# Head masking on ScalarE, loops unrolled, and the token-shifted x laid down by DMA pieces, in a two-part transformer kernel

### What is the reference?

```python
# first half, per head (hs = 8)
attn = einsum('bhtd,bhsd->bhts', q, k) * hs ** -0.5          # causal, plus 4 future scores per row
sm = softmax(where(mask, attn, -inf)); new_x = sm_causal @ v + sm_future @ v_future
x = x + new_x @ W_proj.T; x = x + gelu(layernorm(x) @ W_ff1) @ W_ff2; x = layernorm(x0 + x)

# second half
def shift_tokens(t):
    a, s = split(t, 2, -1)
    s = pad(s, ((0, 0), (1, 0), (0, 0)))[:, :-1]
    return concatenate([a, s], -1)
for i in range(6):
    x = attn_layer(shift_tokens(x), ...) + x    # qkv, l2norm, rotary, local attention, Wo
    x = ffn_layer(shift_tokens(x), ...) + x     # layernorm, gated gelu
x = layernorm(x0 + x)
```

### What does the change do?

1. First half, attention: the products that pick out a head leave GpSimd and become ScalarE copies with a scale column, issued after the second unit of each pair. A unit's transposes wait for the exps of one head at a time.
2. The hardware loops (Fori) of the first half and of the closing LayerNorm become Python loops, with fixed addresses (one of them is shown below; the others differ in the same way).
3. Second half: the mask is added to the scores by eight small matmuls (64 rows, 32 columns) in place of two full ones; the sums of squares (head_sums) 0 and 2 and one cosine product move in the order.
4. The shifted copy of x for a coming round is made by four DMAs per round on the SP queue, in place of two ScalarE copies. The second shifted copy in a round (shift_again) stays on ScalarE.

```diff
-        pool_qm, pool_vm = sig("a_pool_qm", APAIRS), sig("a_pool_vm", 4)
-        pe_s, dve_rmax, dve_nmax, act_exp = sig("a_pe_s", NU), sig("a_dve_rmax", NU), sig("a_dve_nmax", NU), sig("a_act_exp", NU)
+        act_qm, pool_vm = sig("a_act_qm", APAIRS), sig("a_pool_vm", 4)
...
                 pe.wait_ge(tr_kept.handle, tr_kept.at(0, NB))
-                with pe.Fori(0, NB // 2) as i:
+                for i in range(NB // 2):
...
             @block.gpsimd
             def _(pool):
-                with pool.Fori(0, NB) as b:
-                    for p in range(APAIRS):
-                        if p % 2 == 0:
-                            i = p // 2
-                            pool.wait_ge(pe_pv.handle, pe_pv.at(b, UP * (p + 2) - NU))
-                            pool.sem_inc(pool_seen, 1)
-                            nc.gpsimd.tensor_tensor(vm[:, i, :, :], v[:, bass.ds(b * T, T)].rearrange("p (t c) -> p t c", c=P),
-                                                    rowmask[:, i, :].unsqueeze(1).broadcast_to([P, NT, P]), ALU.mult)\
-                                .then_inc(pool_vm.handle, 1)
-                        pool.wait_ge(pe_s.handle, pe_s.at(b, UP * (p - 1)))
+                for b in range(NB):
+                    for p in range(0, APAIRS, 2):
+                        i = p // 2
+                        pool.wait_ge(pe_pv.handle, pe_pv.at(b, UP * (p + 2) - NU))
                         pool.sem_inc(pool_seen, 1)
-                        for k, hd in enumerate(heads(p)):
-                            ins = nc.gpsimd.tensor_tensor(qm[:, p % 2, k, :], qT[:, bass.ds(b * T, T)],
-                                                          headcol[:, hd:hd + 1].broadcast_to([P, T]), ALU.mult)
-                        ins.then_inc(pool_qm.handle, 1)
+                        nc.gpsimd.tensor_tensor(vm[:, i, :, :], v[:, b * T:b * T + T].rearrange("p (t c) -> p t c", c=P),
+                                                rowmask[:, i, :].unsqueeze(1).broadcast_to([P, NT, P]), ALU.mult)\
+                            .then_inc(pool_vm.handle, 1)
...
                 def scores(b, u):
                     p, ts = units[u]
-                    pe.wait_ge(act_exp.handle, act_exp.at(b, u - 1))
-                    pe.wait_ge(pool_qm.handle, pool_qm.at(b, p + 1))
+                    pe.wait_ge(act_exp.handle, act_exp.at(b, 2 * (u - 1)))
+                    pe.wait_ge(act_qm.handle, act_qm.at(b, p + 1))
...
 
                 def turn(b, u):
                     p, ts = units[u]
-                    pe.wait_ge(act_exp.handle, act_exp.at(b, u + 1))
                     pe.wait_ge(dve_pT.handle, dve_pT.at(b, u))
                     for k in range(2):
+                        pe.wait_ge(act_exp.handle, act_exp.at(b, 2 * u + k + 1))
                         for s in range(length(ts) // P):
                             mm = nc.tensor.transpose(ps_t[:, k, s * P:(s + 1) * P],
...
+                def one_head(b, p):
+                    act.wait_ge(pe_s.handle, pe_s.at(b, UP * (p - 1)))
+                    for k, hd in enumerate(heads(p)):
+                        ins = nc.scalar.activation(qm[:, p % 2, k, :], qT[:, part(b, T)], ACT.Copy,
+                                                   scale=headcol[:, hd:hd + 1])
+                    ins.then_inc(act_qm.handle, 1)
+
                 def units_of(b, first):
+                    if first:
+                        one_head(b, 0)
                     for u, (p, ts) in enumerate(units):
                         if u == 0:
                             act.wait_ge(dve_sums.handle, dve_sums.at(b, 0))
...
                                 ins = nc.scalar.activation(probs[:, u % 2, k, at:at + n], ps_s[:, u % 2, k, at:at + n],
                                                            ACT.Exp, bias=nmax[:, t, hd:hd + 1],
                                                            accum_out=csum[:, t, hd:hd + 1])
-                        ins.then_inc(act_exp.handle, 1)
+                            ins.then_inc(act_exp.handle, 1)
+                        if u % UP == 1 and p + 1 < APAIRS:
+                            one_head(b, p + 1)
+                        elif u % UP == 1 and b + 1 < NB:
+                            one_head(b + 1, 0)
...
                     dve.wait_ge(dve_fsum.handle, dve_fsum.at(b, 1))
-                    dve.wait_ge(act_exp.handle, act_exp.at(b, NU))
+                    dve.wait_ge(act_exp.handle, act_exp.at(b, 2 * NU))
...
-        act_xs, pool_xs = sig("act_xs", 3), sig("pool_xs", 1)
+        xs_in = [sig("xs_in%d" % n, 16 * 4) for n in range(2)]
+        act_xs, pool_xs = sig("act_xs", 1), sig("pool_xs", 1)
...
+                def shift(r):
+                    if r >= 2:
+                        sp.wait_ge(pe_vw.handle, pe_vw.at(r - 1, 0))
+                        sp.wait_ge(pool_xs.handle, pool_xs.at(r - 2, 1))
+                    if r >= NB:
+                        sp.wait_ge(dve_ff.handle, dve_ff.at(r - NB + 1, 0))
+                    for n in range(4):
+                        rows, late = slice(32 * n, 32 * n + 32), n // 2
+                        sp.dma_start(xs[rows, r % 2, late:], xT[rows, batch_at(r, T - late)])\
+                            .then_inc(xs_in[r % 2].handle, 16)
+
                 def swaps(r):
 
                     for j in range(NQ):
                         s = j % RING
+                        if j == 2 and 0 < r < ROUNDS - 1:
+                            shift(r + 1)
                         sp.wait_ge(act_raw.handle, act_raw.at(r, 2 * j + 2))
                         sp.wait_ge(pool_qk.handle, pool_qk.at(r, before(j)))
                         for n in range(4):
...
                                 .then_inc(swapped[s].handle, 16)
 
                 def front():
+                    sp.wait_ge(c_ok, 6)
+                    shift(0)
+                    shift(1)
...
                 def low_part(r):
-                    pool.wait_ge(act_xs.handle, act_xs.at(r, 3))
+                    pool.wait_ge(act_xs.handle, act_xs.at(r, 1))
...
                         for k in range(2):
-                            nc.tensor.matmul(ps_a[:, 0, k, :], ident16[:], smask[:], start=True, stop=False,
-                                             skip_group_check=True)
+                            half = slice(64 * k, 64 * k + 64)
+                            for w in range(4):
+                                pick = 64 * k + 32 * min(w, 1)
+                                nc.tensor.matmul(ps_a[32 * w:32 * w + 32, 0, k, :], ident16[half, pick:pick + 32],
+                                                 smask[half, :], start=True, stop=False, skip_group_check=True)
                     c = 2 * g + a
                     for t in range(NT):
...
                     scores(r, 1, 0)
                     scores(r, 1, 1)
-                    pe.wait_ge(dve_ff.handle, dve_ff.at(r, 0))
-                    head_sums(rn, 0)
                     chunks(4, 6)
                     turn(r, 0)
                     scores(r, 2, 0)
                     scores(r, 2, 1)
                     chunks(6, 8)
                     values(r, 0)
+                    pe.wait_ge(dve_ff.handle, dve_ff.at(r, 0))
+                    head_sums(rn, 0)
                     head_sums(rn, 1)
                     chunks(8, 10)
                     turn(r, 1)
...
                     scores(r, 3, 1)
                     chunks(10, 12)
                     values(r, 1)
-                    head_sums(rn, 2)
                     chunks(12, 14)
                     turn(r, 2)
                     chunks(14, NC)
+                    head_sums(rn, 2)
                     values(r, 2)
                     turn(r, 3)
                     head_sums(rn, 3)
...
                     nc.scalar.activation(dst[0:64, :], xT[0:64, batch_at(r)], ACT.Copy).then_inc(done.handle, 1)
                     nc.scalar.activation(dst[64:P, 1:T], xT[64:P, batch_at(r, T - 1)], ACT.Copy).then_inc(done.handle, 1)
...
-                def shift(r):
-                    if r >= 2:
-                        act.wait_ge(pe_vw.handle, pe_vw.at(r - 1, 0))
-                    if r >= NB:
-                        act.wait_ge(dve_ff.handle, dve_ff.at(r - NB + 1, 0))
-                    shifted(xs[:, r % 2, :], r, act_xs)
-
                 def high_part(r):
-                    act.wait_ge(act_xs.handle, act_xs.at(r, 2))
+                    act.wait_ge(xs_in[r % 2].handle, xs_in[r % 2].at(r // 2, 16 * 4))
                     act.wait_ge(pe_qk.handle, pe_qk.at(r, 0))
                     nc.scalar.activation(xs_hi[:], xs[:, r % 2, :], ACT.Copy).then_inc(act_xs.handle, 1)
...
                     if rn + 1 < ROUNDS:
-                        shift(rn + 1)
                         high_part(rn + 1)
...
                     differences(r, 0)
-                    cos(2, 4)
+                    cos(2, 3)
                     totals(r, 0)
+                    cos(3, 4)
                     maxima(r, 1)
...
```

(26 more changed lines are left out.)

### What does the profiler show before the change?

How to read it: one execution, slowest core, us unless ns; L and a number is a source line. 1 busy time by engine, 2 the same in 40 slices (tenths; PEclk the granted TensorE clock), 3 DMA queues, 4 the chain that set the end, 5 groups by cost and what they waited for, 6 DMA issues and landing times. The chain is left out here.

```text
span 2322.7 us, 67575 instructions
## 1 busy us (share of the span) xinstructions
PE 2017.6 (87%) x28560; PEld 1107.5 (48%) x28656; DVE 1361.5 (59%) x1922; ACT 1378.1 (59%) x2392; POOL 1277.5 (55%) x628
## 2 busy tenths in 40 slices
PE   7888888675799999989999998999999998999986
PEld 5555555332344454444554445544445544445442
DVE  1277777642556656565566555565655665566652
ACT  3344444334566666667666667666667666676643
POOL 0122222206566875668755687666777658676540
PEclk9899999886899999999999999999999999999998
DMA  1000000005222333223332232322323323233201
GB/s 46 0 2 1 1 1 1 1 0 164 50 54 74 83 93 74 51 71 96 71 84 50 72 92 65 84 65 65 92 56 84 93 54 86 53 78 75 64 12 37
DMA packets 48632, 133.41 MB, mean 57 GB/s; under 512 B 15268, under 2 KB 18640, under 8 KB 46416
## 3 DMA queue, kind: packets, MB, share of 16 engines
q1 hardware_dynamic: 48336, 129.15, 22.5%
HBM read 26.34 MB, written 2.10 MB: 12 GB/s over the span
## 5 line engine op out<-in xcount | busy, mean ns | idle before, releaser
L885 POOL TENSOR_TENSOR part<-part,rot 128x1024 f32<-128x1024 f32 x192 | 456.5, 2378 | 366.1 <-DMA part<-raw 366.1
L892 POOL TENSOR_TENSOR qk<-part,qk 128x1024 f32<-128x1024 f32 x192 | 457.0, 2380 | 9.6
L984 PE MATMUL ps_b<-wvo,xs 128*32 128x512 f32 x3072 | 383.9, 602 | 13.3 <-ACT vw L1260 9.2
L1398 DVE TENSOR_TENSOR qk<-ps_a,rot 128x512 f32<-128x512 f32 x384 | 262.9, 690 | 192.7 <-ACT raw L1238 132.6
L1238 ACT ACTIVATE raw<-ps_a 128x512 f32<-128x512 f32 x384 | 226.0, 589 | 209.6 <-PE ps_a L950 206.2
L1260 ACT ACTIVATE vw<-ps_b 128x512 f32<-128x512 f32 x384 | 223.8, 595 | 170.2 <-PE ps_b L984 169.7
L898 POOL TENSOR_TENSOR prob<-prob,sinv 128x1024 f32<-128x1024 f32 x96 | 183.9, 1915 | 180.4 <-DVE sinv L1446 180.1
L1241 ACT ACTIVATE sqr<-raw 128x512 f32<-128x512 f32 x384 | 242.3, 631 | 36.7 <-ACT raw L1238 1.5
L455 ACT ACTIVATE a_probs<-a_bank,a_nmax 128x128 f32<-128x128 f32 (+3 forms) x256 | 132.2, 525 | 176.2 <-DVE a_nmax L479 176.1
L1050 PE MATMUL ps_o<-vw,probT 128*32 128x128 f32 x5952 | 195.4, 279 | 32.0 <-ACT probT L1270 28.9
L950 PE MATMUL ps_a<-xs_hi,wqk_hi 128*128 128x512 f32 x384 | 176.4, 459 | 35.5 <-POOL wqk_lo L866 22.4
(11 more groups left out here) (179 smaller groups left out, 3413.7 us busy)
## 6 DMA issues: line engine op xcount, KB each, us to landing
part<-raw SPq DMA_DIRECT2D x768, 128.0 KB, 2.3
w_load<-in_b_wqk SPq DMA_DIRECT2D x6, 1024.0 KB, 5.1
rot<-in_b_rot SPq DMA_DIRECT2D x6, 1024.0 KB, 4.8
w_load<-in_b_wvT SPq DMA_DIRECT2D x6, 512.0 KB, 3.7
w_load<-in_b_wo SPq DMA_DIRECT2D x6, 512.0 KB, 4.6
w<-in_b_w SPq DMA_DIRECT2D x6, 342.0 KB, 2.9
w<-in_b_w SPq DMA_DIRECT2D x6, 171.0 KB
a_up<-in_x SPq DMA_DIRECT2D x1, 1024.0 KB, 4.8
```

Of the source, the lines that this page charges most:

```text
L885: nc.gpsimd.tensor_tensor(part[:, s, :, :], part[:, s, :, :], rot[:, side, 1:2, :].broadcast_to([P, 2, T]), ALU.mult).then_inc(pool_sin.ha ...
L892: nc.gpsimd.tensor_tensor(qk[:, c:c + 2, WIN:], part[:, s, :, :], qk[:, c:c + 2, WIN:], ALU.add)\
L984: mm = nc.tensor.matmul(ps_b[32 * j:32 * j + 32, w % 2, :], xs[:, r % 2, w * WIN:(w + 1) * WIN], wvo[:, j, :, :].rearrange("p g n -> p (g ...
L1398: nc.vector.tensor_tensor(qk[:, ORDER[i], WIN:], ps_a[:, 1, i % 2, :], rot[:, side, 0, :], ALU.mult)\
```

### How long did it take before?

| | us |
|---|---|
| median of 3 runs | 2331.81 (2328.58 to 2332.75) |
| the profiled execution | 2324.56 |
| its span | 2322.7 |
| busy PE, PEld | 2017.6 (87%), 1107.5 (48%) |
| busy DVE, ACT, POOL | 1361.5 (59%), 1378.1 (59%), 1277.5 (55%) |
| first half's attention stage | about 110 to 420 us of the span |
| the 24 rounds | about 530 to 2290 us of the span |

### Did it help?

The kernel now needs 2.8% less time.

The changed kernel took 2267.5 us, median of 4 runs (2253.89 to 2273.89), against 2330.19 us for the kernel before on the same chip: a ratio of 0.9724 with a 95% interval of 0.9677 to 0.9772. Its profiled execution took 2269.82 us, with a span of 2268.0 us, which is 54.7 us less than the span of before.

What follows compares the result with a forecast made beforehand. With TensorE busy 87% of the span and both changed stages serial chains around it, only waits taken off its path were counted: 33 + 5 + 32 - 5 = 65 us off, about 2267 us, range 2238 to 2300.

Steps and rivals of the forecast that it cites:

- First half's attention: First half, per head pair: TensorE's wait for the exps before its transposes, 33.4 us in 31 waits, goes; 33 us off.
- Unrolled loops: Loops of two iterations each, made Python loops: 5 us allowed as saving.
- Rounds: Second half: LayerNorm tail, sums of squares and mask matmuls together save about 1.4 us by 23 slots, 32 us.
- The tail: Second half: shift copies of 0.62 and 0.63 us leave ScalarE ahead of LayerNorm's Ln; about 0.9 us per round off.
- Sums of squares and masks: Second half: head_sums 0 no longer makes TensorE wait 1.09 us, 0.3 counted; eight small mask matmuls save 0 to 0.8 per round.
- The front of the second half: Start of second half: eight DMA pieces come ahead of the weight loads, costing about 5 us once.
- The strongest way to a slower kernel: Rounds: four more DMAs hold up third chunk pair's swap, 3 us per round, 69 in all, about 2336 us; slower: chance 0.03.

### Why the prediction came true in its sum, and where its steps missed

**The outcome and its main cause.** The kernel went from 2330.19 to 2267.5 us; 2267 us was predicted. The largest part is the first half's attention, which went from 322.0 to 284.2 us (-37.8), and the larger cause there is that GpSimd no longer multiplies while VectorE works. With the products added back as idle work beside ScalarE's copies, read by nobody, the stage took 312.4 us and the kernel 2289.42 us. The other cause in that stage is that TensorE's transposes now wait for the exps of one head at a time: with the transposes waiting for both heads again the stage took 299.4 us and the kernel 2275.05 us. In the second half the one cause shown is that the shifted copy of x left ScalarE: with it back there the rounds took 1655.3 us, against 1631.2 to 1640.4 us, and the kernel 2278.84 us.

**First half's attention, forecast 33 us, measured 37.8.** The mechanism was right: the slow nmax (VectorE's instruction that makes the negated row maximum for the exps; 0.94 us in place of 0.17) and the exps that the transposes waited for. The size was taken from the one wait that TensorE showed, 33.4 us for the exps in 31 waits, 1.08 us a pair, and fell 5 us short. The time from one head pair to the next fell from 9.64 to 8.51 us, by 1.13 us; 0.69 to 0.70 of it came back with the products and 0.42 with the wait for both heads, so the two parts add up. The rest of the 37.8 us lies at the ends of the batches and in one pair of the kernel before that took 2.2 us longer at a granted clock of 0.79. That wait is also not the only place where the nmax acts. With the products back on GpSimd and the per-head wait kept, the wait for exps stayed away and TensorE waited 22.3 us for VectorE's copy of the transposed tiles instead, which queues behind the slow nmax. The stage took 311.0 us. When that run was planned this chain was missed, and 290 to 298 us was expected of it.

**Unrolled loops, forecast 5 us, measured none.** This step failed. The unrolled loops were to save 5 us. The stage up to the first score matmul took 108.8 us with the loops and 110.6 us without; over all seven traces of unrolled kernels it lies between 107.2 and 113.5 us. The rest of the first half took 88.9 us with them and 87.9 to 90.3 us without. The instructions between were the same. The 5 us had no row behind it.

**Rounds, forecast 32 us, measured 24.0 between the two traces** (28 to 33 us when the three later traces of the same second half are set against the one of before). The tail was right: 0.9 us per round was forecast because ScalarE's two shift copies stood ahead of the LayerNorm's Ln, and the stretch from GpSimd's fourth divide (its product that normalises the probabilities) to VectorE's normalise went from 458.7 to 438.4 us over 23 slots, 0.88 us each; with the copies back on ScalarE it was 458.4 us again. A part may be lost behind the normalise: from there to the next sine product the slots took 444.8 us before and 447.8 to 452.1 us in the four traces of the changed second half; what makes this up was not isolated.

**Sums of squares and masks, forecast 0.3 us and 0 to 0.8 us per round.** The sum of 1.4 us per round has 0.2 us for the masks. The order brought an early gain and took it back. In the new order the first divide comes earlier (23.1 to 25.0 us less over the slots than in the old order) and the third later (18.7 to 25.3 us more), and the kernel in the old order took 2269.98 us, not told apart from 2267.5. The forecast saw that the matmuls only move and still booked 7 us for them. Full mask matmuls gave 2264.02 us, so the small ones bring nothing measurable beside the new order. Together they may still bring something: with the shift copies back on ScalarE but the new order and the small masks kept, the rounds were 9.1 us shorter than before. From the first sine product to the third divide, without the unchanged middle stretch, the slots took 348.2 us before, 340.2 us with the new order and full masks, 337.3 us with the small masks and the old order, and 332.9 to 337.6 us with both. That would fit two changes that take off the same wait, but no run undid both at once, so it is not shown.

**The front of the second half, forecast 5 us lost, measured 4.9.** The direction was reasoned, the size had no row behind it. From the end of the first half to the first projection it took 29.9 us after 25.0, since eight DMA pieces are issued ahead of the weight loads; with the copies on ScalarE it was 24.3 us.

**The strongest way to a slower kernel** was that the DMA pieces would hold up the swap of the third chunk pair, 3 us in every round. It did not happen. From the second divide to the third the slots took 240.9 us with the pieces and 239.3 us without them, both in the new order, and 215.6 us with the pieces in the old order.

**The sum.** 65 us was forecast, and 62.7 us is the difference of the medians, 54.7 us that of the two spans. Between the two traces, the loops' stages were 3.2 us longer where 5 us less was booked, and the rounds were booked 8 us too high; the attention stage, booked 5 us too low, made up a part. That the median came within 1 us of the forecast is luck: the runs of the changed kernel spread over 20 us.

### What carries over to other kernels?

When two engines share a stage, look at the same instruction in the profile with and without the neighbour's work beside it: an instruction of a few columns that takes 0.17 us in one place and 0.94 us in another tells of a neighbour, and the cost is that delay on everything queued behind it, not the neighbour's own busy time. Moving matmuls from one place to another on a full TensorE moves waits; before booking a gain, follow the queue to the next wait on each engine. Work that is only a copy and stands in front of a serial chain (a LayerNorm, a softmax) is well given to the DMA queue, but not ahead of the first loads.

### What did the runs show of the hardware?

VectorE's instruction waits for the end of GpSimd's. In the kernel before, nmax starts at 247.00 us and ends at 247.94; GpSimd's two products run from 245.89 to 247.93. In the 30 pairs of that trace whose slow nmax the timeline shows, it ended 0.01 to 0.02 us after the second product. Groups of the kernel before in the attention stage (count, then busy us and mean ns):

```profile
L488 DVE COPY a_pT<-a_bank 128x768 f32<-128x768 f32 x64 | 60.9, 951 | 2.6 <-PE a_bank L405 2.4
...
L479 DVE SCALAR_TENSOR_TENSOR a_nmax<-a_rmax,a_nflmax 128x2 f32<-128x2 f32 x64 | 34.0, 532 | 2.2
...
L475 DVE TENSOR_REDUCE a_rmax<-a_bank 128x2 f32<-128x768 f32 x32 | 30.6, 957 | 19.4 <-PE a_bank L395 19.3
...
L496 DVE TENSOR_TENSOR a_dfut<-a_fl,a_nmax 128x256 f32<-128x256 f32 x4 | 4.8, 1194 | 0.1
```

The same groups after:

```profile
L494 DVE COPY a_pT<-a_bank 128x768 f32<-128x768 f32 x64 | 61.2, 957 | 1.7 <-PE a_bank L398 1.7
...
L481 DVE TENSOR_REDUCE a_rmax<-a_bank 128x2 f32<-128x768 f32 x32 | 30.6, 957 | 14.4 <-PE a_bank L388 14.4
...
L485 DVE SCALAR_TENSOR_TENSOR a_nmax<-a_rmax,a_nflmax 128x2 f32<-128x2 f32 x64 | 10.5, 164 | 2.2
...
L502 DVE TENSOR_TENSOR a_dfut<-a_fl,a_nmax 128x256 f32<-128x256 f32 x4 | 1.7, 425 | 0.1
```

Only instructions with two inputs in SBUF were slow (nmax 532 ns mean, with 0.94 us once per pair; dfut, the difference that goes into the exps of the future scores, 1194 ns). dfut met another GpSimd product, the one that masks the values: it took 1.45 us in three batches, where it ran beside that product, and 0.43 us in the fourth, where it did not.

```profile
188.19 1.26 POOL L371 TENSOR_TENSOR a_vm<-a_v,a_rowmask 128x512 f32<-128x512 f32 x1
...
188.28 1.45 DVE L496 TENSOR_TENSOR a_dfut<-a_fl,a_nmax 128x256 f32<-128x256 f32 x1
```

The copy and the reduction, which read PSUM, took 951 and 957 ns with the products and 957 and 957 ns without.

The Trainium skill, page "SBUF — State Buffer", section "SBUF: two separate sides", says that VectorE and GpSimd share a pair of ports as "an exclusive lock, not a bandwidth split", and that a VectorE instruction with two SBUF inputs takes part in it only against a GpSimd instruction that reads SBUF. The trace agrees: nmax, with two SBUF inputs, ends 0.01 to 0.02 us after the second product.

What I had not expected is how far so short an instruction reaches: of the 0.78 us that nmax took longer, 0.69 to 0.70 us came out in the time from one head pair to the next (9.20 and 9.21 us in place of 8.51), some 22 us over 32 pairs. The products cost 26.8 us used and 28.2 us unused; what is above the 22 us lies in slower ends of batches (11.45 us in place of 9.89 with them) and in pairs where the granted clock was lower. Whether the products have a part in those clock stretches was not isolated.
